# Two 3x3 convolutions of neighbouring images in one phase, as 64x64 blocks on the four tiles of the TensorE array

### Which function is being tuned?

```python
# x: (32, 64, 112, 112) f32
def _gn(v, G=32, eps=1e-5): ...                    # group norm over pairs of channels
x = x + L0(_gn(x))    # each channel shifted by its own offset, then 64x64 product + bias
x = x + L1(_gn(x))    # one 3x3 kernel for every channel, zero padding
h = _gn(x)            # layer 2
edge = resize_bilinear(haar_edge(h))
t = bn1(conv3x3(h, w1)); t = where(t > 0, t, a * t)          # "conv1" of the kernel
x = x + h + bn2(conv3x3(t, w2)) + edge                       # "conv2"
f = rfft2(_gn(x)) * high_mask                                # layer 3, "spectrum"
x = x + irfft2(f * rfft2(weight, s=(112, 112))) + bias       # "conv3": circular 3x3
```

### Which lines change?

Conv2 of image i and conv3 of image i-1 no longer run one after the other in 128x128 products. One phase of 17 "pairs" does both, in 64x64 products that leave the zero quarters out: 9 or 18 a chunk for each quarter, 54 in place of 18 whole ones. A product's place in the array follows from the partitions of its operands and of its accumulator. In pair q the upper two tiles (input partitions 0 to 63) end chunk q-2 of conv3 and begin chunk q of conv2, and the lower two begin chunk q-1 of conv3 and end chunk q-1 of conv2; a full pair has 27 products for each tile, issued in turn over the four tiles. PSUM banks are given out anew (3 for conv2, 2 for conv3, 2 for layer 0). Layer 0 of i+1 runs between the pairs from q = 2, two chunks each, and the whole split of layer 1 from q = 12. The split of layer 3 moves to the next iteration, three chunks a step from k = 1 of layer 1, so that the stores and loads through DRAM for the spectrum lie there; the spectrum starts at k = 7 of layer 1 in place of 3 and has its last seven steps in conv1 in place of three. The statistics and splits of layer 0 start beside layer 1. The loads of the next image and the stores of the output move accordingly. The reference's arithmetic is the same apart from the order of additions.

```diff
-FFT_AT = 3
-L0_AT = 4
-X_AT = 2
-GN1_AT = 8
-L0_WITH = 4
+FFT_AT = 7
+FFT_L1 = K1 - FFT_AT
+FFT_GAP = 4
+FFT_C1 = STEPS - FFT_L1 - FFT_GAP
+PAIRS = K1 + 2
+L0_AT = 2
+L0_WITH = 2
+GN0_AT = 9
+GN1_AT = 10
...
-    return {12: (10, 11), 13: (12, 13), 14: (14,)}.get(k, (k - 2,) if k >= 2 else ())
+    return range(3 * (k - 1), 3 * k) if 1 <= k <= K1 // 3 else ()
...
+def split0_with(k):
+
+    return range(2 * k, 2 * k + 2) if 0 <= k < K0 // 2 else ()
+
+
+def split1_with(q):
+
+    return range(3 * (q - GN1_AT - 2), min(3 * (q - GN1_AT - 1), K0)) if q >= GN1_AT + 2 else ()
+
+
+def stats0_with(k):
+
+    return range(2 * (k - 2), 2 * (k - 1)) if 2 <= k <= K0 // 2 + 1 else ()
 
 
 def layer0_with(k):
 
     first = L0_WITH * (k - L0_AT)
     return range(first, min(first + L0_WITH, K0)) if k >= L0_AT else ()
+
+
+def tile_products(whiches):
+
+    return [(dx, which, wp, rp) for dx in range(3) for which in whiches for wp, rp in ((0, 0), (0, 1), (1, 0))]
+
+
+C2_TILES = {(0, 0): tile_products((1,)), (1, 0): tile_products((0, 1)), (0, 1): tile_products((0, 1)), (1, 1): tile_products((0,))}
+C3_TILES = {(0, 0): tile_products((0, 1)), (1, 0): tile_products((1,)), (0, 1): tile_products((0,)), (1, 1): tile_products((0, 1))}
...
+        C2B, C3B, L0B = PS[0:3], PF[0:2], PF[2:4]
...
+            def store_rows(b):
+                for u in range(UNITS):
+                    store_t3(b, u)
+                t3_stored(b)
+                for g in range(RING):
+                    load_planes(b, g)
...
-            def conv2(i, k):
-                s0, n = chunk(k)
-                eng.wait_ge(c1_lo, due(i, K0, min(k + 1, K0)))
-                if k < 2:
-                    eng.wait_ge(c1_act, due(i, 2 * K0, 2 * (K0 - 1 + k)))
-                if k >= CB:
-                    eng.wait_ge(c2_ev, due(i, K1, k - CB + 1))
-                products(bank(PS[k % CB], n * W), conv_terms(P2w, lambda which, dx, part: win(Hb, s0 - 1 + which, n, part, dx - 1)))\
-                    .then_inc(c2_mm, 1)
...
-            def conv3(b, k):
-                s0, n = chunk(k)
-                u = min(k // 2, UNITS - 1)
-                if k == 0:
-                    eng.wait_ge(fl[3], due(b, 1, 1))
-                if k % 2 == 0 and k // 2 < UNITS:
-                    eng.wait_ge(y_in[u % 2], due(b, 32 * SLOT_UNITS[u % 2], 32 * (u // 2 + 1)))
-                if k >= CB:
-                    eng.wait_ge(c3_ev, due(b, K1, k - CB + 1))
-
-                def rhs(which, dx, part):
-                    off = (u % 2) * (U + 2) * YROW + (s0 - U * u + which) * YROW + part * (W + 2) + 2 - dx
-                    return at(Y, 2 * (U + 2) * YROW, [[YROW, n], [1, W]], off)
-                products(bank(PS[k % CB], n * W), conv_terms(P3w, rhs)).then_inc(c3_mm, 1)
+            def pair(i, b, q, fore, back):
+
+                a, a2, c, c2 = (k if on and 0 <= k < K1 else None for k, on in ((q, fore), (q - 1, fore), (q - 1, back), (q - 2, back)))
+
+                def conv2(k, half):
+                    s0, n = chunk(k)
+                    out = []
+                    for to in range(2):
+                        acc = bass.AP(C2B[k % 3], to * C * 512, [[512, C], [W, n], [1, W]])
+                        column = []
+                        for dx, which, wp, rp in C2_TILES[half, to]:
+                            m = (dx * 2 + which) * 128 + to * C
+                            rhs = at(Hb, ASIZE, [[ROW, n], [1, W]], FRONT + (s0 + which) * ROW + rp * PITCH + dx - 1, half * C, C)
+                            column.append((acc, P2w[half * C:(half + 1) * C, wp, m:m + C], rhs))
+                        out.append(column)
+                    return out
+
+                def conv3(k, half):
+                    s0, n = chunk(k)
+                    u = min(k // 2, UNITS - 1)
+                    out = []
+                    for to in range(2):
+                        acc = bass.AP(C3B[k % 2], to * C * 512, [[512, C], [W, n], [1, W]])
+                        column = []
+                        for dx, which, wp, rp in C3_TILES[half, to]:
+                            m = (dx * 2 + which) * 128 + to * C
+                            off = (u % 2) * (U + 2) * YROW + (s0 - U * u + which) * YROW + rp * (W + 2) + 2 - dx
+                            rhs = at(Y, 2 * (U + 2) * YROW, [[YROW, n], [1, W]], off, half * C, C)
+                            column.append((acc, P3w[half * C:(half + 1) * C, wp, m:m + C], rhs))
+                        out.append(column)
+                    return out
+
+                none = [[], []]
+                upper3 = conv3(c2, 0) if c2 is not None else none
+                lower3 = conv3(c, 1) if c is not None else none
+                upper2 = conv2(a, 0) if a is not None else none
+                lower2 = conv2(a2, 1) if a2 is not None else none
+
+                def tile(first, second, column, t, opens, closes, first_done, second_done):
+
+                    n1, n2 = len(first[column]), len(second[column])
+                    if t < n1:
+                        acc, lhs, rhs = first[column][t]
+                        mm = nc.tensor.matmul(acc, lhs, rhs, start=opens[0] and t == 0, stop=closes[0] and t == n1 - 1)
+                        if t == n1 - 1:
+                            mm.then_inc(first_done, 1)
+                    elif t < n1 + n2:
+                        acc, lhs, rhs = second[column][t - n1]
+                        mm = nc.tensor.matmul(acc, lhs, rhs, start=opens[1] and t == n1, stop=closes[1] and t == n1 + n2 - 1)
+                        if t == n1 + n2 - 1:
+                            mm.then_inc(second_done, 1)
+
+                if c2 is not None:
+                    eng.wait_ge(c3_half, due(b, 2 * K1, 2 * c2 + 2))
+                if c is not None:
+                    if c == 0:
+                        eng.wait_ge(fl[3], due(b, 1, 1))
+                        if fore:
+                            eng.wait_ge(ed_act, due(i, 5 * EDGES, 5 * EDGES))
+                    if c % 2 == 0 and c // 2 < UNITS:
+                        eng.wait_ge(y_in[c // 2 % 2], due(b, 32 * SLOT_UNITS[c // 2 % 2], 32 * (c // 4 + 1)))
+                    if c >= 2:
+                        eng.wait_ge(c3_ev, due(b, K1, c - 1))
+                eng.sem_inc(tiled, 1)
+                first2 = min([len(c3[column]) for c3, c2_ in ((upper3, upper2), (lower3, lower2)) for column in range(2)
+                              if c2_[column]] + [99])
+                for t in range(max(len(c3[column]) + len(c2_[column])
+                                   for c3, c2_ in ((upper3, upper2), (lower3, lower2)) for column in range(2))):
+                    if t == first2:
+                        if a is not None:
+                            eng.wait_ge(c1_lo, due(i, K0, min(a + 1, K0)))
+                            if a < 2:
+                                eng.wait_ge(c1_act, due(i, 2 * K0, 2 * (K0 - 1 + a)))
+                            if a >= 3:
+                                eng.wait_ge(c2_ev, due(i, K1, a - 2))
+                        if a2 is not None:
+                            eng.wait_ge(c2_half, due(i, 2 * K1, 2 * a2 + 2))
+                        eng.sem_inc(tiled, 1)
+                    for column in range(2):
+                        tile(upper3, upper2, column, t, (False, True), (True, False), c3_mm, c2_half)
+                        tile(lower3, lower2, column, t, (True, False), (False, True), c3_half, c2_mm)
...
-                    layer1(i, k)
-                    if back and k == FFT_AT:
-                        eng.wait_ge(l0_ev, due(i, K0, K0))
+                    layer1(i, k, back)
+                    if back and k < 2:
+                        average(3, b, k)
+                    if front and GN0_AT <= k < GN0_AT + 2:
+                        if back and k == GN0_AT:
+                            eng.wait_ge(gv[3], due(b, 6, 6))
+                        average(0, n, k - GN0_AT)
                     if back and k >= FFT_AT:
                         spectrum_step(b, k - FFT_AT)
                 if back:
-                    spectrum_step(b, STEPS - 7)
+                    spectrum_step(b, FFT_L1)
+                if front:
+                    eng.wait_ge(gv[0], due(n, 6, 6))
+                elif back:
+                    eng.wait_ge(gv[3], due(b, 6, 6))
                 average(2, i, 0)
                 if back:
-                    spectrum_step(b, STEPS - 6)
+                    spectrum_step(b, FFT_L1 + 1)
                 average(2, i, 1)
                 if back:
-                    spectrum_step(b, STEPS - 5)
-                    spectrum_step(b, STEPS - 4)
+                    spectrum_step(b, FFT_L1 + 2)
+                    spectrum_step(b, FFT_L1 + 3)
                 for k in range(K0):
                     conv1(i, k)
-                    if back and k < 3:
-                        spectrum_step(b, STEPS - 3 + k)
-                    if back and k == 3:
+                    if back and k < FFT_C1:
```

(180 more changed lines are left out.)

98 lines of the change are left out of this document (38 added, 60 removed).

### What did one profiled run look like?

How to read it: one execution, slowest core, us unless ns; L and a number is a source line. 1 busy time by engine, 2 the same in 40 slices (tenths; PEclk the granted TensorE clock), 3 DMA queues, 4 the chain that set the end, 5 groups by cost and what they waited for, 6 DMA issues and landing times.

```text
span 9260.4 us, 161999 instructions
## 1 busy us (share of the span) xinstructions
PE 8603.9 (93%) x54400; PEld 4749.2 (51%) x54400; DVE 5478.0 (59%) x9877; ACT 4093.7 (44%) x8130; POOL 1996.7 (22%) x2282
## 2 busy tenths in 40 slices
PE   3899999999999999999999999999999999999998
PEld 1455555555555455554555555555555555555554
DVE  3656665566655566655666555666556566556653
ACT  1444543444543445434445434455344454344552
POOL 1122211222212222212222122222122221122221
PEclk9999999999999999999999999999999999999999
DMA  3444455554555444555445555445554455544445
GB/s 83 93 104 98 102 116 115 113 102 97 113 111 120 104 98 102 115 115 112 103 98 111 113 118 105 98 101 116 114 116 102 99 109 111 120 104 100 99 85 105
DMA packets 2011334, 981.76 MB, mean 106 GB/s; under 512 B 1976278, under 2 KB 1977031, under 8 KB 2010439
## 3 DMA queue, kind: packets, MB, share of 16 engines
q1 hardware_dynamic: 1741126, 850.97, 43.2%
q10 hardware_dynamic: 269312, 119.57, 7.1%
HBM read 544.12 MB, written 532.46 MB: 116 GB/s over the span
## 4 chain that ended last, share of the span: by engine, by line
PE 63%; DVE 9%; ACT 9%; issue 7%; DMA 5%; POOL 4%; SPq 2%; ACTq 0%; POOLq 0%; DVEq 0%
PE PS L436 63%; DMA Y<-rowsy 5%; DVE Hb L974 3%; POOL X L1221 2%; ACT leak L645 2%; ACT g L645 2%; ACT stage L645 1%; POOL ebuf L1218 1%; POOL ebuf L1217 1%; ACT z L645 1%; ACT A L645 1%; DVE ST L875 1%; DVE A L919 1%; SPq L257 1%; ACT relu L704 1%
## 5 line engine op out<-in xcount | busy, mean ns | idle before, releaser
L436 PE MATMUL PS<-Y,P3w 128*128 128x448 f16 x8640 | 1686.9, 352 | 174.1 <-DMA Y<-rowsy 147.0
L436 PE MATMUL PS<-A,PKw 128*128 128x448 f16 x8640 | 1668.2, 348 | 98.7 <-issue 52.0
L436 PE MATMUL PS<-Hb,P2w 128*128 128x448 f16 x8640 | 1585.4, 344 | 33.7 <-DVE X L983 33.7
L436 PE MATMUL PS<-A,P1w 128*128 128x448 f16 x8064 | 1599.5, 353 | 17.0 <-DVE P1w L948 17.0
L645 ACT ACTIVATE last_tmp<-PS,PR 128x448 f32<-128x448 f32 (+1 forms) x480 | 295.1, 615 | 2739.9 <-PE PS L436 2739.9
L436 PEld LDWEIGHTS PS<-Y,P3w 128*128 128x128 f16 x8640 | 817.8, 99 | 986.4 <-issue 271.5
L436 PEld LDWEIGHTS PS<-A,PKw 128*128 128x128 f16 x8640 | 810.8, 97 | 874.7 <-issue 93.9
L436 PEld LDWEIGHTS PS<-Hb,P2w 128*128 128x128 f16 x8640 | 801.5, 96 | 813.2 <-issue 46.7
L436 PEld LDWEIGHTS PS<-A,P1w 128*128 128x128 f16 x8064 | 773.7, 97 | 785.3 <-issue 24.8
L1227 POOL TENSOR_TENSOR X<-X,last_tmp 128x448 f32<-128x448 f32 (+1 forms) x480 | 532.3, 1109 | 2741.5 <-ACT last_tmp L645 2741.5
L875 DVE BATCH_NORM_STATS2 ST<-X 128x6 f32<-128x448 f32 (+1 forms) x1792 | 1051.7, 611 | 22.0 <-ACT X L645 22.0
(11 more groups left out here) (91 smaller groups left out, 9368.4 us busy)
## 6 DMA issues: line engine op xcount, KB each, us to landing
shifted<-stage SPq DMA_DIRECT2D x448, 232.0 KB, 3.6
moved<-shifted SPq DMA_DIRECT2D x2048, 50.8 KB, 2.1
A<-moved SPq DMA_DIRECT2D x448, 232.0 KB, 9.2
planes<-rows SPq DMA_DIRECT2D x512, 203.0 KB, 3.7
rowsy<-ystage SPq DMA_DIRECT2D x512, 199.5 KB
X<-x SPq DMA_DIRECT2D x448, 224.0 KB, 3.9
Y<-rowsy ACTq DMA_DIRECT2D x384, 256.5 KB, 4.9
rows<-stage SPq DMA_DIRECT2D x384, 232.0 KB, 4.5
```

The costliest lines, as they stand in the source:

```text
L436: mm = nc.tensor.matmul(dst, lhs, rhs, start=opens and t == 0, stop=t == len(terms) - 1)
```

### How long did it take before?

| what | value |
|---|---|
| median time of 3 runs | 9268.19 us (9267.66 to 9269.79) |
| profiled execution: its time, its span | 9262.19 us, 9260.4 us |
| TensorE matmul (PE) busy | 8603.9 us, 93% |
| VectorE (DVE), ScalarE (ACT), GpSimd (POOL) busy | 5478.0, 4093.7, 1996.7 us |
| share of TensorE in the chain that ended last | 63% |
| granted TensorE clock, mean | 0.976 of full speed |

### What did the forecast say?

TensorE was taken to bound conv2 and conv3. 21 us saved in tiles and 5 us of Y wait, less 3 for changes and 5 for a new wait, gave 18 us for each of 31 iterations: 8720 us, range 8500 to 9230.

### Did it help?

New time over old: 1.1339, so slower.

The kernel after takes 10511.54 us (median, 10508.66 to 10515.59), the kernel before beside it 9268.99 us. The ratio is 1.1339 (95% interval 1.132 to 1.1359): 13.4% slower, 40.1 us more for each of the 31 iterations. The forecast was 8720 us.

A forecast was written before the change was run, and what follows sets the result against it.

The forecast's parts named there:

- the tiled phase: Conv2 and conv3 in 64x64 products: about 420 rounds, 81 us in place of 100.3 and 2 us, so 21 us less.
- the wait for Y: TensorE's 5 us wait for the load of Y was to go, since the spectrum ends earlier in conv1.
- changing between tiled and whole products: Some 30 changes between whole-array and tiled products in an iteration, charged at 3 us.
- a new wait in layer 1: Layer 3's splits, store and reload of the planes must fit seven steps, about 25 us; 5 us charged.
- Four 64x64 products on four tiles: In the paired phase, a round of four side by side costs what one whole matmul costs, 0.193 us.
- Weight loads: Four loads beside four products were not to bind a round; unhidden, some 65 ns more a round, 27 us in all.
- the 38 ns a couple of the small edge products: Edge products of 56 columns, each with its weight load, come 38 ns apart; four couples, 152 ns, fit a round's 193.

### Why was the prediction wrong?

The prediction gave the tiled phase 21 us an iteration, let the wait for Y go (5 us), charged 3 us for changing between tiled and whole products and 5 us for a new wait in layer 1, and came to 18 us less an iteration. Measured were 40.1 us more.

**What held.** Four 64x64 products on four tiles take the time of one whole product: a full pair of chunks takes 5.19 us, against 27 x 0.193 = 5.21 us forecast and 6.91 us with whole products. Weight loads stay hidden, as argued from the 38 ns a couple of the small edge products. The Trainium skill, "TensorEngine Tiling (Array Packing)", Key Properties, states that different tiles can load weights and multiply in parallel; the trace agrees, with 0.192 us for a round of four. The same list of the Trainium skill says that a change of tiling mode drains TensorE. No row shows a drain as such; going to whole products and back cost 0.23 us, so the nine such trips of an iteration cost about 2 us (an estimate), where the forecast had 3. With the gather in 4 DMAs and X's loads moved, in both kernels alike, tiles against whole products were worth 366.6 us, 11.8 an iteration.

**The term that was too large.** The 21 us for the tiled phase were still too much, and not because of the rounds: 14 pairs of 5.19 us and 9.7 us for the first pair and the last two make 82 us an iteration, where the forecast had 81. What it had too large is what they replace. It took 100.3 us from the profile before, with 51.7 us for conv3, where some products ran at the lower clock behind a wait for Y (18 of them took 5.95 us, where 18 take 3.62 later). At the 0.192 us of the whole products the same 504 take 96.7 us, and the small ones 2.0. So 16 to 17 us were to be had, less 2 for the changes and 1.9 for a wait for VectorE ahead of an average, which the kernel with whole products hardly has (2.8 us in all, against 61.6): about 12 (an estimate from these rows), which is what was measured.

**The step that failed.** It is the account of the waits: "the Y wait of 5 us goes" and "5 us for a new wait", with nothing at all for the time that SyncE takes to issue DMAs. Conv2 + conv3 fell by 11.1 us (118.5 to 107.4), but layer 1 and conv1 together rose by 51.4 us (163.8 to 215.2). TensorE's busy share was read as the bound, and the change moves all three trips through DRAM (layer 0's gather, layer 3's rows, Y) off the places where long products covered them.

**The main cause: the gather in SyncE's queue.** Layer 0 now runs between the first pairs of the paired phase (conv2 and conv3 in 64x64 products), so its gather of 64 channels had to be issued during the spectrum's last steps. Each takes 0.97 us to issue, and 12 or 13 stand ahead of each store of the spectrum's result, which has two slots. TensorE waited 517.0 us for it. With the gather issued as 4 DMAs of the same bytes (each channel's own offset left out, so that the address no longer comes from a register either) these waits were gone and the kernel took 9856.54 us in place of 10511.54: 20.8 of the 40.1 us. Before, the same 63 us of issuing lay beside the end of conv1 and conv2, behind the last store of the spectrum's result. The Trainium skill, "DMA: Bandwidth & Descriptors", Rules for kernel authors, says that spreading DMAs over several issuing engines adds no bandwidth and only saves sequencer issue time; here that time was the bound, as the 20.8 us show, though no run spread them.

**The second: layer 3's trip through DRAM inside layer 1.** The prediction had splits, stores and reload fit seven steps, about 25 us, with 5 us of new wait, on engines that were half busy there. With the gather grouped and the loads of X moved behind the stores, layer 1 still took 108.0 us in place of 94.2, with 112 products fewer. Busy share says nothing of a chain. The chain has four links, and each one taken away uncovered the next: X loads issued ahead of the stores (3.5 us), the reload itself (8.3 us, with the spectrum on the rows of the image before), two staging slots that hold ScalarE in its order while stores land (4.8 us), and the loads of X (6.7 us for seven eighths of their bytes). These loads share the DMA engines with the stores, and VectorE's statistics, which stand ahead of the spectrum in its order, wait for them; no run tells the two apart. All four out, with the gather grouped and Y loaded earlier, the kernel took 9069.35 us, 2.2% less than before: 6.6 us an iteration, and not the 18 forecast, though that kernel leaves work out.

**The third: Y.** The prediction said that the spectrum, ending earlier in conv1, frees Y. The wait that it counted was another one. Before, TensorE waited ahead of conv3's fifth chunk, for the third load of Y; that is 129.5 of the 147.0 us. In the kernel after this wait is gone, and the one for the first load stands ahead of the second pair. First the kernel before, then the kernel after:

```profile
5138.85 3.62 PE L436 MATMUL PS<-Y,P3w 128*128 128x448 f16 x18
5147.35 5.95 PE L436 MATMUL PS<-Y,P3w 128*128 128x448 f16 x18 [4.88 <-DMA Y<-rowsy]
...
5114.32 3.64 PE L596 MATMUL PS<-Hb,P2w 64*64 64x448 f16 x27
5126.38 0.55 PE L596 MATMUL PS<-Hb,P2w 64*64 64x448 f16 x1 [8.41 <-DMA Y<-rowsy]
```

ScalarE issues the first loads of Y behind all its work for conv1, however early the spectrum ends, and conv2 alone, some 50 us of whole products, used to cover them. In the change conv3 begins one pair after conv1, and the waits for Y went from 147.0 to 281.5 us in all. Issuing the load earlier gave only 2.1 us an iteration back, since the fold of the weights then bound the same point (4.4 us) and layer 1 got longer.

**The clock.** The mean granted clock is lower in such a wait and for some microseconds behind it. The wait for Y, the 8 us behind it and the pairs that follow, in the kernel after:

```profile
5118.00:5127.60 9.60, 1.22 (x16) 0.76 (x20) 2.45 (x3) 2.37 (x7) 4.09 (x4) 0.59 1.03 161
5127.60:5135.60 8.00, 8.00 (x128) 4.54 (x122) 0.68 (x1) 0.00 (x0) 0.00 (x0) 0.85 1.23 210
5135.60:5189.30 53.70, 53.64 (x955) 30.03 (x949) 25.49 (x45) 5.70 (x9) 9.22 (x9) 1.00 0.49 97
```

Of the two levels, 2.4 and 1.2 GHz, the lower one was granted in part of the first two stretches. The two pairs behind the wait take 12.2 us (5126.38 to 5138.62) in place of 10.4, so a wait of 8.4 us costs about 10. In all of layer 1 the mean was 0.84, where before it was 0.96.

**What stays open.** No run made the whole change good with all of the work in it, and about 11 us an iteration between the forecast and the best run are not assigned one by one. The tiles' smaller gain (11.8 us, changes between tiled and whole products included, where the forecast had 21 less 3) is about 6 of it; a wait for the fold of the weights (4.4 us) is in it too. No run tells whether the gather costs its time by the number of its DMAs or by their addresses from a register. Why layer 1 took 4.9 us more when Y came earlier was not isolated.

### What carries over to other kernels?

Tiles for weight matrices with empty quarters do deliver: a round of four 64x64 products costs one whole product, weight loads included. But before you merge two phases of a full engine, list each trip through DRAM and say which long phase covers it now and which will cover it then, with its chain of issue, landing and slots; busy shares don't answer this. And count the issue time of the queue: 64 small DMAs at 0.97 us are 62 us in which nothing behind them starts, so what is waited for should go ahead of them, or the DMAs be made fewer, as the run with 4 shows. Another queue might do as well, but no run tried it.

### What did the runs show of the hardware?

- SyncE issued the gather's DMAs, each with its address from a register that is loaded first, 0.97 us apart, before and after the change; the stores of ystage with fixed addresses took 0.3 to 0.7 us each.
- A 64x64 product has the same latency as a whole one (359 ns against 353 to 361), and the four of a round start within about 0.02 us of each other, with the rounds 0.19 us apart and their weight loads of 107 ns hidden.
- GpSimd's small copy of ystage took 810 ns in place of 432, in the same form and number. It took 808 to 810 in every kernel with the change, also with whole products and with the gather in 4 DMAs, so neither is the reason; it stays open.
